# Cross attention on one NeuronCore: order of the score halves, a ring of three banks, closing steps and clearing spread

## The chip, the cores and the metric

The kernel runs on one core of one Trainium2 chip. The metric is the device time of one execution in microseconds. Each of the kernel's engines (TensorE, VectorE, ScalarE, GpSimd, and SyncE, written SP, which only issues DMAs) has its own instruction stream; they are ordered by semaphores alone.

## The reference

A decoder of two layers over x [8, 512, 256] with a context [8, 1601, 256], all float32. Six sublayers follow each other, each with a residual sum and a layer norm: windowed attention, cross attention, a mixture of experts, a memory layer, a second cross attention and a quantised feed-forward. The change touches the first cross attention alone, 16 heads of 16:

```python
def heads(x, W, b):
    y = x @ W.T + b
    return y.reshape(B, -1, NUM_HEADS, D_K).transpose(0, 2, 1, 3)
qh = heads(q, Wq, bq)
kh = heads(k, Wk, bk)
vh = heads(v, Wv, bv)
scores = jnp.einsum('bhqd,bhkd->bhqk', qh, kh) / jnp.sqrt(jnp.float32(D_K))
attn = jax.nn.softmax(scores, axis=-1)
out = jnp.einsum('bhqk,bhkd->bhqd', attn, vh)
out = out.transpose(0, 2, 1, 3).reshape(B, S, D_MODEL)
return out @ Wo.T + bo
...
x = _layernorm(x + _L0_xattn_ref(x, ctx_1024, ctx_1024, ...), axis=-1)
```

## The kernel before

`cross_attention` (L956) works in 32 units: 8 batches by 4 groups of 4 heads. q and k were projected before and lie in DRAM as three bfloat16 parts each; six products of parts, stacked on 96 partitions, give a score.

Each unit's scores are computed twice. The *first scores* (`first_scores`, L1132) have queries on partitions: per head and tile of 128 queries one row of 1601 keys, in two halves of 801 and 800 that use the two-bank PSUM tiles pA0 and pA1 in turn. Each half is two matmuls, and VectorE takes its maximum (`maxes`, L1270). 32 halves make a unit. Six small VectorE instructions (`split_max`, L1279) then join the halves and split the negated maximum into three bfloat16 parts. The *second scores* (`second_scores`, L1145) have keys on partitions: 13 key tiles (the last of 65 keys) by 4 heads, one matmul of 512 queries each, with the three parts of the maximum as three more rows of the contraction, so that the maximum is already subtracted. ScalarE takes the exponential (`exps`, L1229), and `times_v` (L1154) multiplies by V in float32, four heads side by side in the array, summing in pO over the 13 tiles; a column of ones gives the denominators. After a unit ScalarE copies pO (`copy_o`).

Second scores use two banks, pB0 and pB1, by the parity of the head, so one waits for the exponential two before. A single bank, misc, serves all else: the turning of the split maxima (`rows_pe`, `rows_act`: two groups of eight transposes, each copied by ScalarE straight into rows 96 to 98 of qx) and a batch's eight closing steps of `Tail` (L254): four `out` (output projection, evicted by VectorE with the residual sum and the statistics) and four `turn` (transposing the normalised rows, evicted by ScalarE). In between come the reciprocal of the denominators (`dve_invert`), their spreading through DRAM and the product on GpSimd (`pool_scale`), and `dve_normalize`.

The order is written out by hand. During unit u the first scores of unit u+1 are finished and those of u+2 begun: `HALVES_NEXT` and `HALVES_AFTER` give 3, 3, 3, 3, 2, 2, 2, 1, 2, 3, 3, 3, 2 halves in the 13 tiles. `ORDER_1` to `ORDER_3` say how halves, second scores and the previous tile's times-V alternate inside a tile. Closing steps of the batch before stand in the second unit of a batch, out in tiles 1 to 4 and turn in tiles 6 to 9; the maxima are turned in tiles 9 and 10; the reciprocal is at tile 3 of the first unit. `over_batches` writes batches 0 and 7 out and puts 1 to 6 into a loop of three rounds, two batches each, on every engine. SP loads a unit's q, k and v (14 DMAs) up to three units ahead and clears the 9.3 MB buffer `sent`, in four parts, during batch 0.

Of the kernel before, what the change touches and what calls it, by code (L numbers as in the profile page):

```python
# [16 lines left out]
P = 128  # L17
# [236 lines left out]
class Tail:  # L254
# [9 lines left out]
    def __init__(self, nc, ctx, g, sem, mem, d, bo, xT_out, heads=None, terms=None, factor=1.0, row=None,  # L264
                 final=None):
# [24 lines left out]
        self.misc = mem.ps("misc", [P, 512])  # L290
# [37 lines left out]
    def pe(self, pe, step, b, par, n):  # L328
        what, k = step
        self.wait_freed(pe, n - 1)  # L330
        if what == "out":
# [3 lines left out]
            for i, (lhsT, rhs) in enumerate(terms):  # L335
                mm = pe.matmul(self.misc[:, 0:D], lhsT, rhs, start=(i == 0), stop=(i == len(terms) - 1))
        else:
            pe.wait_ge(self.xn_ready, b * QT + k + 1)
            for c in range(KC):
                mm = pe.transpose(self.misc[:, c * P:(c + 1) * P], self.xn[:, k, c * P:(c + 1) * P],  # L340
                                  self.g.ident[:, :])
        mm.then_inc(self.misc_done, 1)

    def act(self, act, step, b, n):
        what, k = step
        if what == "turn":
            act.wait_ge(self.misc_done, n)
            if k == 0:
                act.wait_ge(self.xt_free, b + 1)
            act.activation(self.xt[:, :, k * P:(k + 1) * P],  # L350
                           self.misc[:, 0:D].rearrange("p (c t) -> p c t", c=KC), ACT.Copy).then_inc(self.freed, 1)

    def dve(self, dve, step, b, par, n):
        what, k = step
        if what == "turn":
            return
        dve.wait_ge(self.misc_done, n)
        if what == "out":
# [4 lines left out]
            if self.row is not None:  # L363
                dve.tensor_tensor(y, self.misc[:, 0:D], self.row, ALU.mult).then_inc(self.freed, 1)
# [4 lines left out]
            else:  # L369
                dve.scalar_tensor_tensor(out=y, in0=x, scalar=self.factor, in1=self.misc[:, 0:D],  # L370
# [585 lines left out]
def cross_attention(nc, g, d, q_parts, k_parts, v_in, xT_out, cleared_out):  # L956
# [11 lines left out]
    STEPS_B = KT * HPG  # L968
# [15 lines left out]
    def plan(b):  # L984
        first, last = isinstance(b, int) and b == 0, isinstance(b, int) and b == B - 1
        n = 2 if first else 2 + 2 * HG + (b - 1) * (2 * HG + len(TAIL_STEPS))
        out, i = {}, 0
        for hg in range(HG):
            for kt in range(KT):
                row = []  # L990
                if (hg, kt) in tail_at and not first:
                    row.append(tail_at[hg, kt])
                if kt in ROWS_AT and not (last and hg == HG - 1):
                    row.append(("rows", ROWS_AT.index(kt)))
                out[hg, kt] = []
                for step in row:
                    i += 1
                    out[hg, kt].append((step, n + i))
        return out

    after_last = 2 + 2 * U - 2 + (B - 1) * len(TAIL_STEPS)
    with ExitStack() as ctx:
        sem, mem = Sems(nc, ctx, "xa"), Mem(nc, ctx, "xa")
        t = Tail(nc, ctx, g, sem, mem, d, "L0_xattn_bo", xT_out, heads="L0_xattn")
# [4 lines left out]
        NP_ = 2 * HPG  # L1009
        probs = mem.sb("probs", [P, NP_, S])  # L1010
        half_max = mem.sb("half_max", [P, QT, HPG, 2])
        negmax = mem.sb("negmax", [P, 2, QT * HPG])
        max_parts = mem.sb("max_parts", [P, QT, HPG, MAXR], BF16)
# [12 lines left out]
        def unit_of(b, hg):  # L1026
            return b * HG + hg
# [24 lines left out]
        def _(sp):  # L1052
# [21 lines left out]
            def body(b, par, used):  # L1074
                for hg in range(HG):
                    to = later(b, hg, 2)
                    if exists(*to):
                        load(*to)
# [1795 lines left out]
```

## Time and profile before

| | us |
|---|---|
| median of 3 runs | 4278.07 (4277.4 to 4279.56) |
| the profiled execution | 4281.9 |
| its span | 4280.3 |
| TensorE busy in the span | 3502.6 (82%) |
| VectorE busy | 2356.4 (55%) |
| ScalarE busy | 1866.7 (44%) |
| groups of the stage: maxima, VectorE L1276, 1024 of 987 ns | 977.0 |
| exponentials, ScalarE L1238, 1664 of 596 ns | 921.6 |
| second scores, TensorE L1151, 1664 of 389 ns | 640.0 |
| first scores, TensorE L1141, 2048 of 346 ns | 540.4 |
| times V, TensorE L1163, 3328 of 606 ns, up to four at once | 510.3 |

The span is one profiled execution from its first to its last instruction. Busy times of matmuls hold their drain, so neighbours overlap and a group's sum can be more than its share of the span. Idle time before a group is put down to what released it. In a timeline, instructions of a kind that follow each other are one row, with their count, the start of the first and the length from there to the end of the last.

### The profile page before, as it was taken

What the parts mean: (1) busy time and instruction counts of PE and PEld (TensorE: products, weight loads), DVE (VectorE), ACT (ScalarE), POOL (GpSimd) and SP (SyncE); (2) the same over time, 40 slices, a digit from 0 to 9 for tenths busy, and PEclk for the clock granted to TensorE, in tenths of its full rate; (3) what the DMA queues carried; (4) which work ended last, traced back from release to release, by engine and by line L of the source; (5) the groups of instructions that cost most, each with busy time, mean ns of one, the idle gap of its engine ahead of it and who ended that gap; (6) DMA issues with size and microseconds to landing.
All of it is one profiled execution on the core that took longest, in us unless ns stands there. A gap on an engine that the chain in (4) does not pass through costs nothing. (4 is left out here: it accounts for less than half of the span.)

```text
span 4280.3 us, 61600 instructions
## 1 busy us (share of the span) xinstructions
PE 3502.6 (82%) x19866; PEld 1838.6 (43%) x19866; DVE 2356.4 (55%) x3830; ACT 1866.7 (44%) x3293; POOL 440.0 (10%) x478
## 2 busy tenths in 40 slices
PE   6999974877999999999999966399954799998453
PEld 3766652461233323332333315266632466666311
DVE  6334422637777767776777711144456565653586
ACT  3544432503666666666666641122221334333132
POOL 0011120020010101101010112500032000000001
PEclk8999987986999999999999986699976899999775
DMA  7434426565633443344333106211124021111100
GB/s 218 111 87 84 90 48 235 181 156 100 102 50 44 64 50 54 50 52 58 47 49 51 29 11 230 73 46 45 46 80 163 5 67 51 36 38 39 45 30 35
DMA packets 274529, 326.42 MB, mean 76 GB/s; under 512 B 79288, under 2 KB 228160, under 8 KB 271922
## 3 DMA queue, kind: packets, MB, share of 16 engines
q1 hardware_dynamic: 258994, 275.27, 28.9%
q0 software_dynamic: 15232, 47.20, 4.0%
q8 instruction: 179, 2.93, 0.3%
q14 instruction: 124, 1.02, 0.1%
HBM read 220.84 MB, written 100.66 MB: 75 GB/s over the span
## 5 line engine op out<-in xcount | busy, mean ns | idle before, releaser
L1276 DVE TENSOR_REDUCE xa_half_max<-xa_pA 128x1 f32<-128x801 f32 (+1 forms) x1024 | 977.0, 987 | 421.3 <-PE xa_pA L1141 373.4
L1238 ACT ACTIVATE xa_probs<-xa_pB 128x512 f32<-128x512 f32 (+1 forms) x1664 | 921.6, 596 | 493.7 <-PE xa_pB L1151 489.3
L1151 PE MATMUL xa_pB<-xa_qx,xa_kx 99*128 99x512 bf16 (+1 forms) x1664 | 640.0, 389 | 60.3 <-ACT xa_probs L1238 24.0
L1141 PE MATMUL xa_pA<-xa_kx,xa_qx 96*128 96x512 bf16 (+2 forms) x2048 | 540.4, 346 | 65.2 <-DVE xa_half_max L1276 35.7
L1163 PE MATMUL xa_pO<-xa_probs,xa_v 128*32 128x512 f32 (+1 forms) x3328 | 510.3, 606 | 4.3 <-issue 4.3
L1151 PEld LDWEIGHTS xa_pB<-xa_qx,xa_kx 99*128 99x128 bf16 (+1 forms) x1664 | 161.8, 98 | 675.3 <-ACT xa_probs L1238 437.8
L1141 PEld LDWEIGHTS xa_pA<-xa_kx,xa_qx 96*128 96x128 bf16 x2048 | 190.1, 100 | 229.9 <-DVE xa_half_max L1276 82.8
L1622 PE MATMUL et_p<-ek_w,et_xT 128*128 x568 | 258.2, 598 | 1.2 <-ACT et_xT L1660 1.1
L765 DVE TENSOR_REDUCE wa_negmax<-wa_pA 128x4 f32<-128x768 f32 x128 | 122.3, 958 | 245.0 <-PE wa_pA L603 242.2
L2049 PE MATMUL mx_pS<-mx_cn,mx_pT 128*128 128x256 f32 (+1 forms) x832 | 192.8, 390 | 13.8 <-ACT mx_probs L2171 13.8
L2029 PE MATMUL mx_pS<-mx_cT,mx_qk 128*128 128x512 f32 (+1 forms) x512 | 183.2, 510 | 7.0 <-ACT mx_qk L2118 7.0
L2049 PEld LDWEIGHTS mx_pS<-mx_cn,mx_pT 128*128 128x128 f32 (+1 forms) x832 | 160.8, 195 | 46.1 <-ACT mx_probs L2171 22.9
L1660 ACT ACTIVATE et_xT<-et_px 128x256 f32<-128x256 f32 x71 | 27.2, 383 | 341.0 <-PE et_px L1614 341.0
L701 ACT ACTIVATE wa_probs<-wa_pB 128x512 f32<-128x512 f32 (+1 forms) x256 | 142.0, 591 | 71.8 <-PE wa_pB L619 70.4
L1163 PEld LDWEIGHTS xa_pO<-xa_probs,xa_v 128*32 128x32 f32 (+1 forms) x3328 | 88.6, 108 | 170.7 <-ACT xa_probs L1238 92.0
L617 PE MATMUL wa_pB<-wa_qq,wa_kq 111*128 111x128 bf16 (+1 forms) x1024 | 149.8, 225 | 7.1 <-issue 7.1
L1622 PEld LDWEIGHTS et_p<-ek_w,et_xT 128*128 128x128 f32 x568 | 108.6, 192 | 109.1 <-issue 105.6
L1683 DVE TENSOR_TENSOR et_h<-et_p,ek_b 128x512 f32<-128x512 f32 x71 | 49.1, 692 | 182.5 <-PE et_p L1622 182.5
L619 PE MATMUL wa_pB<-identb,wa_mask 128*128 128x128 bf16 (+1 forms) x1024 | 147.9, 221 | 0.0
L2029 PEld LDWEIGHTS mx_pS<-mx_cT,mx_qk 128*128 128x128 f32 x512 | 90.6, 189 | 109.0 <-issue 108.4
L1185 ACT ACTIVATE xa_qx<-xa_misc 3x1024 bf16<-3x1024 bf16 x64 | 65.0, 1016 | 162.5 <-PE xa_misc L1178 161.0
L902 PE MATMUL pc_acc<-pc_cT,pc_wk 128*128 128x404 f32 x256 | 98.6, 531 | 44.8 <-DVE pc_rest L941 32.0
(321 smaller groups left out, 5127.3 us busy)
## 6 DMA issues: line engine op xcount, KB each, us to landing
xa_kx<-kx_parts SPq DMA_DIRECT2D x192, 200.1 KB, 7.4
kx_parts<-pc_parts SPq DMA_DIRECT2D x64, 303.0 KB, 3.1
wa_kq<-k_parts SPq DMA_DIRECT2D x192, 72.0 KB
mx_cT<-in_cT SPq DMA_DIRECT2D x8, 1601.0 KB
vx<-pc_vs SPq DMA_DIRECT2D x50, 256.0 KB
wa_qq<-q_parts SPq DMA_DIRECT2D x192, 64.0 KB
xa_qx<-qx_parts SPq DMA_DIRECT2D x192, 64.0 KB, 7.9
xa_v_raw<-vx SPq DMA_DIRECT2D x32, 384.0 KB
```

Source lines behind the costliest of these rows:

```text
L617: pe.matmul(out, kq[0:ROWS, hg, j, qt * P + lo:qt * P + hi], qq[0:ROWS, hg, j, qt * P:(qt + 1) * P], start=True, stop=False)
L619: mm = pe.matmul(out, mask[:, edge_of(qt), lo:hi], g.identb[:, :], start=False, stop=True)
L701: act.activation(probs[0:m, k % 2, i, :], pB[i][0:m, :], ACT.Exp).then_inc(exped, 1)
L765: dve.tensor_reduce(negmax[:, 0, qt * HPG:(qt + 1) * HPG].rearrange("p (a c) -> p a c", a=2), pA[qt % 2][:, :, 0:2 * WIN].rearrange("p a ( ...
L1141: mm = pe.matmul(pA[h][:, at - lo:at - lo + w], qx[0:SPLIT, hg, j, qt * P:(qt + 1) * P], kx[0:SPLIT, hg, j, at:at + w], start=True, stop=True)
L1151: pe.matmul(pB[j % 2][0:m, :], kx[0:ROWS_B, hg, j, kt * P:kt * P + m], qx[0:ROWS_B, hg, j, :], start=True, stop=True).then_inc(scored, 1)
L1163: mm = pe.matmul(pO[j * VT:(j + 1) * VT, :], v[0:m, hg, kt, j, :], probs[0:m, (n + u_par(hg) * HPG) % NP_, :], start=(kt == 0), stop=(kt = ...
L1238: act.activation(probs[0:m, at, :], pB[j % 2][0:m, :], ACT.Exp).then_inc(exped, 1)
L1276: dve.tensor_reduce(half_max[:, qt, j, h:h + 1], pA[h][:, 0:HALF[h + 1] - HALF[h]], AX.X, ALU.max, negate=True).then_inc(half_maxed, 1)
L1622: mm = pe.matmul(p[j % 2][:, :], xT[:, j % 2, c, :], w[:, bass.ds(e, 1), c, :].rearrange("p a h -> p (a h)"), start=(c == 0), stop=(c == K ...
L2029: mm = pe.matmul(pS[:, at:at + w], qk[:, c, q * P:(q + 1) * P], cT[:, b % 2, c, at:at + w], start=(c == 0), stop=(c == KC - 1))
L2049: mm = pe.matmul(pO, pT[0:m, kt, :], cn[0:m, unit // QT % 2, kt, :], start=(kt == 0), stop=(kt == KT - 1))
```

## The change

- The halves of a unit are dealt 3, 2, 3, 2, ... over the tiles (`FIRST`); inside a tile the order is second score 0, a half, second score 1, the middle half if there are three, second score 2, times V of the tile before, the last half, second score 3.
- misc is given up for a third pB bank. Second scores, the turning of maxima and the closing steps take the three banks in turn, in TensorE's order, and each waits for the release of the use three before (`wait_bank`).
- The split maxima are turned by one transpose of 48 columns, after tile 9; ScalarE copies the result to `max_rows`, and SP places it in qx with three DMAs, for which the unit's first second score waits (`place_rows`).
- The six instructions of the split stand behind six maxima in tiles 6 to 8 instead of in one run.
- The copy of the sums stands behind all four exponentials of tile 0 instead of behind two.
- out stands in tiles 1, 3, 5 and 11 of the second unit, the normalising in tile 1 of the third, turn in tiles 5, 7 and 11 of the third and 1 of the fourth, the reciprocal in tile 6 of the first.
- `sent` is cleared in 16 parts, one a unit from unit 4 on; the zeros come from VectorE instead of GpSimd.
- All eight batches are written out, with no loop.

```diff
@@ Tail @@
-        self.misc = mem.ps("misc", [P, 512])
+        if own_bank:
+            self.misc = mem.ps("misc", [P, 512])
...
-    def pe(self, pe, step, b, par, n):
+    def pe(self, pe, step, b, par, n, bank=None):
         what, k = step
-        self.wait_freed(pe, n - 1)
+        if bank is None:
+            self.wait_freed(pe, n - 1)
+        bank = self.misc if bank is None else bank
...
@@ cross_attention @@
-    HALVES_NEXT = [3, 3, 3, 3, 2, 2, 2] + [0] * (KT - 7)
-    HALVES_AFTER = [0] * 7 + [1, 2, 3, 3, 3, 2]
-    AHEAD = sum(HALVES_AFTER)
-    assert sum(HALVES_NEXT) + AHEAD == HALVES
-    F, N = "first", "second"
-    ORDER_3 = ((F, 0), "v", (N, 0), (F, 1), (N, 1), (F, 2), (N, 2), (N, 3))
-    ORDER_2 = ((N, 0), (F, 0), (N, 1), "v", (N, 2), (F, 1), (N, 3))
-    ORDER_1 = ((N, 0), (N, 1), "v", (N, 2), (F, 0), (N, 3))
-    ROWS_AT = (9, 10)
-
-    tail_at = {(1, 1 + i + (i >= QT)): step for i, step in enumerate(TAIL_STEPS)}
-    INVERT_AT, NORMALIZE_AT = (0, 3), (1, 1 + QT)
...
+    STEPS = KT * HPG
+    PARTS = MAXR * TILES
+    RING = 3
+    FIRST = [3, 2] * (KT // 2) + [2]
+    AHEAD = sum(FIRST[7:])
+    assert sum(FIRST) == HALVES
+    ROWS_AT, CLEARS = 9, 16
+    out_at = {(1, 1): 0, (1, 3): 1, (1, 5): 2, (1, 11): 3}
+    turn_at = {(2, 5): 0, (2, 7): 1, (2, 11): 2, (3, 1): 3}
+    INVERT_AT, NORMALIZE_AT = (0, 6), (2, 1)
...
+    use(("rows", 0))
+    for u in range(U):
+        for kt in range(KT):
+            for j in range(HPG):
+                use(("second", u, kt, j))
+            if closing(u, kt):
+                use(("close", *closing(u, kt)))
+            if kt == ROWS_AT and u + 1 < U:
+                use(("rows", u + 1))
+    for step in closes:
+        use(("close", B - 1, step))
...
-        pB = [mem.ps(f"pB{k}", [P, 512]) for k in range(2)]
+        pB = [mem.ps(f"pB{k}", [P, 512]) for k in range(RING)]
...
+        def wait_bank(pe, what):
+            n = number[what] - RING
+            if n < 0:
+                return
+            user = last_use[n]
+            if user[0] == "second":
+                pe.wait_ge(exped, exp_count(*user[1:]))
+            elif user[0] == "rows":
+                pe.wait_ge(rows_copied, user[1] + 1)
+            else:
+                t.wait_freed(pe, close_count(*user[1:]))
...
+            def place_rows(u):
+                sp.wait_ge(rows_copied, u + 1)
+                after(sp, scored, (u - HG + 1) * STEPS)
+                for i in range(MAXR):
+                    sp.dma_start(qx[SPLIT + i:SPLIT + i + 1, u % HG, :, :].rearrange("a j (q t) -> a (j q) t", t=P),
+                                 max_rows[i * TILES:(i + 1) * TILES, u % 2, :]).then_inc(rows_set, 16)
...
-            over_batches(sp, body)
-            sp.wait_ge(cleared, 16 * HG)
...
+            for u in range(U):
+                if u + 2 < U:
+                    load(u + 2)
+                if u + 1 < U:
+                    place_rows(u + 1)
+                if HG <= u < HG + CLEARS:
+                    clear(u - HG)
+            sp.wait_ge(cleared, 16 * CLEARS)
...
-            after(pe, exped, n - 1)
...
+            wait_bank(pe, what)
...
+        def rows_pe(pe, u):
+            pe.wait_ge(parts_ready, u + 1)
+            wait_bank(pe, ("rows", u))
+            pe.transpose(bank(("rows", u))[:, :].bitcast(BF16)[0:PARTS, 0:P],
+                         max_parts[:, :, :].rearrange("p i k -> p (i k)"), g.identb[:, :]).then_inc(rows_turned, 1)
+        def rows_act(act, u):
+            act.wait_ge(rows_turned, u + 1)
+            after(act, rows_set, (u - 1) * (16 * MAXR))
+            act.activation(max_rows[:, u % 2, :], bank(("rows", u))[:, :].bitcast(BF16)[0:PARTS, 0:P], ACT.Copy).then_inc(rows_copied, 1)
...
+            for u in range(U):
+                for kt in range(KT):
+                    halves = firsts(u, kt)
+                    second_scores(pe, u, kt, 0)
+                    for first in halves[0:1]:
+                        first_scores(pe, *first)
+                    second_scores(pe, u, kt, 1)
+                    for first in halves[1:len(halves) - 1]:
+                        first_scores(pe, *first)
+                    second_scores(pe, u, kt, 2)
+                    if kt >= 1:
+                        times_v(pe, u, kt - 1)
+                    elif u >= 1:
+                        times_v(pe, u - 1, KT - 1)
+                    for first in halves[1:][-1:]:
+                        first_scores(pe, *first)
+                    second_scores(pe, u, kt, 3)
+                    if closing(u, kt):
+                        b, step = closing(u, kt)
+                        wait_bank(pe, ("close", b, step))
+                        t.pe(pe, step, b, b % 2, close_count(b, step), bank(("close", b, step)))
+                    if kt == ROWS_AT and u + 1 < U:
+                        rows_pe(pe, u + 1)
...
+                    for nu, half in firsts(u, kt):
+                        maxes(nu, half)
+                        if half == HALVES - 1:
+                            split_max(nu, 0)
+                        elif half < CHAIN - 1 and nu == u + 2:
+                            split_max(nu - 1, half + 1)
```

`firsts(u, kt)` gives the halves that fall into a tile, up to 14 of unit u+2 among them.

## Rows read from the trace of the kernel before

**Rows 1.** Windows view, the stage; columns: window, length, busy PE, PEld, DVE, ACT, POOL, PEclk, DMA, GB/s.

```profile
1026.00:2526.00 1500.00, 1409.16 (x7721) 471.16 (x7721) 1023.20 (x1319) 1003.74 (x1785) 110.78 (x147) 0.99 0.37 50
```

**Rows 2.** Page, costliest groups; columns: xcount, busy, mean ns, idle before, releaser.

```profile
L1151 PEld LDWEIGHTS xa_pB<-xa_qx,xa_kx 99*128 99x128 bf16 (+1 forms) x1664 | 161.8, 98 | 675.3 <-ACT xa_probs L1238 437.8
```

**Rows 3.** Timeline of a two-half tile; columns: start, length, instruction, count, idle before.

```profile
1176.82 0.39 PE L1151 MATMUL xa_pB<-xa_qx,xa_kx 99*128 99x512 bf16 x1
...
1177.04 0.51 PE L1141 MATMUL xa_pA<-xa_kx,xa_qx 96*128 96x512 bf16 x2
...
1177.24 2.24 ACT L1238 ACTIVATE xa_probs<-xa_pB 128x512 f32<-128x512 f32 x4 [0.72 <-PE xa_pB L1151]
...
1177.39 0.90 PE L1151 MATMUL xa_pB<-xa_qx,xa_kx 99*128 99x512 bf16 x2
...
1177.59 2.07 DVE L1276 TENSOR_REDUCE xa_half_max<-xa_pA 128x1 f32<-128x800 f32 x2 [0.88 <-PE xa_pA L1141]
...
1177.89 0.10 PEld L1151 LDWEIGHTS xa_pB<-xa_qx,xa_kx 99*128 99x128 bf16 x1 [0.53 <-ACT xa_probs L1238]
...
1178.47 0.38 PE L1151 MATMUL xa_pB<-xa_qx,xa_kx 99*128 99x512 bf16 x1
...
1178.78 1.06 PE L1163 MATMUL xa_pO<-xa_probs,xa_v 128*32 128x512 f32 x8
...
1179.78 0.39 PE L1151 MATMUL xa_pB<-xa_qx,xa_kx 99*128 99x512 bf16 x1
```

**Rows 4.** Timeline of a three-half tile: its first second score and the next tile's.

```profile
1120.73 0.39 PE L1151 MATMUL xa_pB<-xa_qx,xa_kx 99*128 99x512 bf16 x1
...
1124.42 0.39 PE L1151 MATMUL xa_pB<-xa_qx,xa_kx 99*128 99x512 bf16 x1
```

**Rows 5.** Timeline of the last unit: second scores of two tiles.

```profile
2495.61 0.60 PE L1151 MATMUL xa_pB<-xa_qx,xa_kx 99*128 99x512 bf16 x2
...
2498.49 0.61 PE L1151 MATMUL xa_pB<-xa_qx,xa_kx 99*128 99x512 bf16 x2
```

**Rows 6.** Timeline of ScalarE: copies of the sums of units 2, 4, 5 and 6.

```profile
1162.74 0.59 ACT L1242 ACTIVATE xa_oT<-xa_pO 128x512 f32<-128x512 f32 x1
...
1252.47 0.60 ACT L1242 ACTIVATE xa_oT<-xa_pO 128x512 f32<-128x512 f32 x1
...
1305.26 0.60 ACT L1242 ACTIVATE xa_oT<-xa_pO 128x512 f32<-128x512 f32 x1
...
1349.96 0.60 ACT L1242 ACTIVATE xa_oT<-xa_pO 128x512 f32<-128x512 f32 x1
```

**Rows 7.** Timeline of TensorE's weight loads behind the loop's jump.

```profile
1585.26 0.13 PEld L1141 LDWEIGHTS xa_pA<-xa_kx,xa_qx 96*128 96x128 bf16 x2 [5.31 <-issue]
...
1591.82 0.38 PEld L1163 LDWEIGHTS xa_pO<-xa_probs,xa_v 128*32 128x32 f32 x8 [2.71 <-issue]
```

**Rows 8.** Timeline of one closing step, out: TensorE and VectorE.

```profile
1256.95 1.93 PE L336 MATMUL xa_misc<-xa_woP,xa_oT 128*128 128x256 f32 x8
...
1259.06 0.42 DVE L370 SCALAR_TENSOR_TENSOR xa_y<-x_tokens,xa_misc 128x256 f32<-128x256 f32 x1 [1.31 <-PE xa_misc L336]
...
1260.54 0.18 DVE L380 BATCH_NORM_AGGREGATE xa_mv<-xa_stats 128x2 f32<-128x6 f32 x1
```

**Rows 9.** Timeline of VectorE behind the first split of maxima.

```profile
1013.16 0.99 DVE L1276 TENSOR_REDUCE xa_half_max<-xa_pA 128x1 f32<-128x801 f32 x1 [4.15 <-PE xa_pA L1141]
```

**Rows 10.** Timeline of SP's queue: first and last of 14 issues of a load.

```profile
1204.39 0.32 SPq L1060 DMA_DIRECT2D xa_kx<-kx_parts  x1
...
1210.85 3.43 SPq L1068 DMA_DIRECT2D xa_v_raw<-vx  x1
```

**Rows 11.** Page, DMA issues: KB each, us to landing.

```profile
xa_qx<-qx_parts SPq DMA_DIRECT2D x192, 64.0 KB, 7.9
```

**Rows 12.** Timeline of GpSimd: spreading and multiplying the reciprocals.

```profile
1224.21 1.96 POOL L404 DMA_DIRECT2D xa_spread<-xa_inv_dram  x4 [1.78 <-DMA xa_inv_dram<-xa_inv]
...
1231.77 4.54 POOL L408 TENSOR_TENSOR xa_oT<-xa_oT,xa_spread 128x2048 f32<-128x2048 f32 x1 [5.60 <-DMA xa_spread<-xa_inv_dram]
```

More of the change, by code:

```diff
@@ L1001, in cross_attention, with closing @@
-    after_last = 2 + 2 * U - 2 + (B - 1) * len(TAIL_STEPS)
+    STEPS = KT * HPG
[8 more added lines that the diff above has]
+    INVERT_AT, NORMALIZE_AT = (0, 6), (2, 1)
+    def closing(u, kt):
+        b, at = u // HG - 1, (u % HG, kt)
+        if b >= 0 and at in out_at:
+            return b, ("out", out_at[at])
+        if b >= 0 and at in turn_at:
+            return b, ("turn", turn_at[at])
+        return None
@@ new lines, in firsts, with use @@
+    def firsts(u, kt):
+        n = (u + 1) * HALVES + AHEAD + sum(FIRST[:kt])
+        return [(k // HALVES, k % HALVES) for k in range(n, n + FIRST[kt]) if k < U * HALVES]
+    closes = [("out", q) for q in range(QT)] + [("turn", q) for q in range(QT)]
+    last_use, number = [], {}
+    def use(what):
+        number[what] = len(last_use)
+        last_use.append(what)
+    use(("rows", 0))
[7 more added lines that the diff above has]
+                use(("rows", u + 1))
@@ L1026, in unit_of @@
-        def unit_of(b, hg):
-            return b * HG + hg
-        def later(b, hg, k):
-            return (b + (hg + k) // HG, (hg + k) % HG)
-        def exists(b, hg):
-            return not (isinstance(b, int) and b >= B)
-        def halves_at(b, hg, kt):
-            out = []
-            for k, counts, before in ((1, HALVES_NEXT, AHEAD), (2, HALVES_AFTER, 0)):
-                to = later(b, hg, k)
-                if exists(*to):
-                    n = before + sum(counts[:kt])
-                    out += [(*to, half) for half in range(n, n + counts[kt])]
-            return out
@@ L1046, in turned_count, with bank, exp_count @@
-        def turned_count(b):
-            p = plan(b)
-            return [n for row in p.values() for step, n in row if step == ("turn", QT - 1)][0]
+        def bank(what):
+            return pB[number[what] % RING]
+        def exp_count(u, kt, j):
+            return u * STEPS + kt * HPG + j + 1
+        def wait_bank(pe, what):
[9 more added lines that the diff above has]
+                t.wait_freed(pe, close_count(*user[1:]))
@@ L1266, in _, with maxes @@
+            copy_o(U - 1)
+            for step in closes:
+                t.act(act, step, B - 1, close_count(B - 1, step), bank(("close", B - 1, step)))
         @block.vector
         def _(dve):
+            dve.memset(nothing[:, :], 0.0).then_inc(nothing_set, 1)
             t.wait_loaded(dve)
-            def maxes(b, hg, half):
-                u, tile, h = unit_of(b, hg), half // 2, half % 2
-                j, qt = tile // QT, tile % QT
+            def maxes(u, half):
+                tile, h = half // 2, half % 2
```

347 lines of the change are left out of this document (128 added, 219 removed).

## The prediction

> **What bounds the kernel now.** The stage that changes, from its first second score to its last exponential, runs 1026 to 2526 us, and the windows view shows TensorE busy for 1409 of those 1500 us at a granted clock of 0.99, VectorE and ScalarE for about two thirds [rows 1]. That looks like a TensorE limit, but "busy" holds the drain of each matmul. Next come the groups: TensorE's loading of second-score weights sat idle 675 us, 438 of them until an exponential freed its bank, while ScalarE, which computes those exponentials, was itself busy for only 1004 us of the 1500 [rows 1, 2]. Two engines that wait for each other across two banks are a loop, not a load. Last, the timeline of one key tile gives the loop's pieces. I write N for a second score, F for a half of first scores, V for the four heads' times-V, A for a key tile with three F, B for one with two.
>
> From the start-to-start distances of one B tile [rows 3]: N to F 0.22, F to next 0.35, N to V 0.31, V to next 1.00 us; an exponential starts 0.42 after its N, follows another by 0.56, and its bank is free 0.65 after its start (1177.24 to 1177.89); a maximum starts 0.55 after its F and takes 0.99 [rows 3, 9]; its bank comes free some 0.05 later, as a bank does after an exponential (1177.24 + 0.60 to 1177.89). N to N is 0.22, since two in a row show 0.60 with one of 0.39 [rows 3, 5]. The B tile lasts 2.96 (1176.82 to 1179.78); TensorE's own steps in it are 4 N, 2 F, one V: 2.67. The rest is the wait of 0.5 in front of the third score named by its row. An A tile lasts 3.70 against 3.01 of own steps [rows 4], and in the last unit, without any F, a tile still takes 2.88 against 1.97 [rows 5]: the two banks alone hold it. A unit of 13 tiles takes 44.7 us, one with closing steps 52.8 [rows 6].
>
> **The steady unit after.** Tiles go A, B six times and then one B. I walk a pair with these distances, each N waiting for the exponential three before it. A: N0 0, F0 0.22, N1 0.57. F1 would follow at 0.79, but it needs the maximum of the B tile's last F, which started 0.57 before N0: its maximum runs from -0.02 to 0.97, so F1 starts at 1.02. N2 1.37, V 1.68, F2 2.68, N3 3.03. B: N0 3.25, F0 3.47, N1 3.82; N2 could go at 4.04, but its bank holds A's N3: 3.03 + 0.42 + 0.65 = 4.10. V 4.41, F1 5.41, N3 5.76, next A 5.98. The exponentials keep up: four ready every 3 us need 4 x 0.56. So a pair takes 5.98 against 3.70 + 2.96 = 6.66 now. TensorE's own steps are 5.69 of it, so the old wait is nearly gone, and what is late next is TensorE itself. A B tile behind a B tile takes 2.73. Unit: 6 x 5.98 + 2.73 = 38.6.
>
> To this come, per unit: the turn of the split maxima (one transpose with a bank of the ring) 0.3, less than the two groups of eight transposes that now stand in tiles 9 and 10 and are part of the 44.7; the copy of the sums, now behind all four exponentials of tile 0 instead of behind the second: it starts at 3.45 + 0.56 = 4.01 and releases V of tile 1 at 4.66, not 4.41, so 0.25; the six small split instructions on VectorE, 0.2 us each, spread behind maxima: VectorE needs 2.5 maxima x 0.99 per 3.0 us tile, so its idle time hides them; without that cover they would cost 1.2. I add 0.1 for unevenness: 39.25. Gain 44.7 - 39.25 = 5.45, for 30 units 163.5. The last unit but one has F in its first seven tiles only: 7/13 of 5.45 plus six tiles at the last unit's gain. There N2 waits for the exponential of the previous N3 (0.65), then V, N3, exponential: 0.65 + 0.31 + 1.00 + 0.42 = 2.38 instead of 2.88, so 0.5 a tile: 2.9 + 3.0 = 5.9. Last unit 13 x 0.5 = 6.5.
>
> **The loops' back edges.** All eight batches are written out, where batches 1 to 6 stood in a loop of two. At the jump back TensorE sits 5.31 and then 2.71 us with nothing that the profile shows as releaser ("issue") [rows 7]: 8.0 idle, plus an estimated 1.6 to refill the chain of engines (0.42 + 0.56 + 0.65 from above), 9.6 a jump, two jumps, 19.2. The boundary from batch 0 to batch 1, which is no jump, shows no such gap: two units over it take 89.7, or 44.9 each [rows 6]. The Trainium skill (Runtime: NRT & Kernel Launch, "Instruction fetch mechanics") says that a taken branch outside the fetched pages stops the sequential prefetch and must fetch first; by it the 19.2 go and the longer straight program costs nothing. If the stall belonged to the change of batch, whatever the code, it would stay and the time would be 19 us higher. The trace has it only at the jump, which agrees with the page.
>
> **Closing steps.** Seven units have them inside; now they add 52.8 - 44.7 = 8.1. After: an "out" is eight matmuls, 1.93 us with the last one's tail, so 1.73 between neighbours [rows 8]. Its evicting chain on VectorE lasts 1.66 (1259.06 to 1260.72) and starts about when the next tile's N0 does; that tile's first maximum comes at 2.1 instead of 0.77, and F2 must wait for it to 3.16 instead of 2.45: 0.5 more over the pair, while the 0.23 wait of F1 disappears. 2.0 to 2.2 each, four of them 8.8. A "turn" (two transposes, one more use of the ring) 0.25, four: 1.0. Four normalising instructions in front of a maximum 0.65. The reciprocal, moved from tile 3 to tile 6, delays only F with slack. Sum 10.5, so 2.4 x 7 = 17 is lost: what before fell into waits now falls on a busy TensorE. The scaled sums come later, too: the reciprocal stands at tile 6, some 21 us into the unit, and from it to the end of the product on GpSimd it is about 16 us (the spreading DMAs begin at 1224.21, 3 us behind it, and the product ends at 1236.31) [rows 12]; out at tile 1 of the next unit comes at about 45, 8 us later.
>
> **Ends.** Start: VectorE stands 4.15 us between the last split and the next maximum [rows 9], for 16 transposes and a copy of 1 us between them; one transpose leaves 1.1: 3. At the end the three banks let an out or a turn run while the one before is evicted (0.6 us from the last matmul's end to the end of the reading, 1258.88 to 1259.48): 3. The clearing, 16 small pieces instead of 4, and the zeroing moved from GpSimd to VectorE cost nothing: SP has most of a unit for them and VectorE waits for a load there anyway.
>
> **The added wait.** The rows of maxima go through ScalarE's copy, then three DMAs on SP, and N0 of the next unit waits for them, with all of TensorE's queue behind it. From the end of tile 9 there are 3.25 + 2.73 + 2.73 = 8.7 us. The chain: copy 0.3, three issues of 0.3 to 0.4, landing. No such DMA is in the trace; the nearest small one, the storing of the reciprocals, lands in 1.8 us [rows 12], the qx loads of 64 KB in 7.9 [rows 11]. So 3.3 to 9.4 us; I take 1.8, since 12 KB is nearer to it, and zero cost. On SP, a load stands in front of each of them, 14 issues over 10 us [rows 10], but it was released a whole unit earlier, behind the previous rows; its own first use is eleven tiles later. GpSimd placing V sits behind the closing steps to tile 1 of the fourth unit; SP needs that at tile 9.
>
> **The sum.** 3 + 163.5 + 5.9 + 6.5 + 19.2 + 3 - 17 = 184. The profiled execution took 4281.9 (span 4280.3); 4098. It is 3.8 above the median of the timed runs, 4278.1: I forecast 4094.
>
> **Rivals.**
> (1) More waits of the kind of F1. Two banks of first scores are kept, and a delay of VectorE reaches F two later. For it: maxima are still released late by F, and VectorE's chain has 2.43 of 2.99 us a tile. If the pair is 6.3 and the closing cost stays, a unit is 41.5: 30 x 2.25 = 67 more, 4162.
> (2) The third bank does nothing, only the order helps: A stays 3.70, B 2.96: 6 x 3.70 + 7 x 2.96 = 42.9, with rows and copy 43.3. Gain 1.4 x 30 + 19 + 6 - 17 = 50: 4228. Against it: the row of the third score names an exponential two back.
> (3) Slower: the rows come late. Where a load's 10 us of issues stood between the copy and the row DMAs, with landing 7.9, the chain would be 19.4 against 8.7: 10.7 x 31 = 332, giving 4426. It decides from 5.9 us of lateness (184/31). By the order of SP's instructions it needs a load held back by a unit.
> (4) The clock. It is at 0.99 over the stage with these waits in it [rows 1]. If more cycling of banks brought it down to half, a pair's 5.69 of steps would double; for a tenth of the stage that is 0.1 x 31 x 37 = 115, 4209. The Trainium skill (TensorE: Matmul & The Clock Gate, "A second HAM failure mode: psum-queue depth-cycling") says that such micro-idles make the clock swing; by it 4209, by the row 4094. The row speaks against it.
>
> **Chances and range.** Forecast 0.72, (1) 0.16, (2) 0.06, (3) 0.04, (4) 0.02. Below the forecast the bound is TensorE's own steps: 5.69 a pair and closing at 1.73 an out, 4094 - 31 x 1.8 = 4038; above it rival (1). The range is 4048 to 4165. What can be told from no change is 0.2%, 8.6 us: faster 0.95, same 0.01, slower 0.04.
>
> **What would show it.** Distances between copies of the sums near 39.3 and, with closing, 50; N's wait for exponentials gone from the top of the waits; no 5 us gap at a jump; F1 of A tiles waiting about 0.2 for a maximum; row DMAs landing in 2 us, with no wait at N0. It is wrong if units are over 41, if the clock in the stage is below 0.98, or if N0 waits for DMA.

## The result and the profile after

| | before | after |
|---|---|---|
| median of 4 runs each, us | 4277.73 (4275.68 to 4279.56) | 4077.45 (4074.07 to 4081.39) |
| the profiled execution | 4281.9 | 4081.4 |
| its span | 4280.3 | 4079.0 |
| first to last second score | 1498.2 | 1303.6 |
| mean granted clock over the span | 0.905 | 0.904 |

The ratio is 0.9531 (95% interval 0.9517 to 0.9544): faster by 4.7%, with the time 17 us below the forecast of 4094 and inside the range. The changed kernel, run again later (e0 below), gave 0.953 (0.9515 to 0.9545).

The windows view of the stage, with the columns of [rows 1]:

```profile
1021.00:2326.00 1305.00, 1270.65 (x7260) 424.78 (x7258) 1000.26 (x1320) 905.44 (x1754) 113.14 (x151) 1.00 0.46 63
```

VectorE and ScalarE have as much to do as before and do it in 195 us less. TensorE is busy for 97% of the stage, at full clock. The costliest groups of the page, to be laid beside [rows 2], say whom it still waits for:

```profile
L1267 DVE TENSOR_REDUCE xa_half_max<-xa_pA 128x1 f32<-128x801 f32 (+1 forms) x1024 | 973.5, 986 | 260.6 <-PE xa_pA L1156 215.9
...
L1156 PEld LDWEIGHTS xa_pA<-xa_kx,xa_qx 96*128 96x128 bf16 x2048 | 150.2, 98 | 583.0 <-DVE xa_half_max L1267 417.4
L1166 PEld LDWEIGHTS xa_pB<-xa_qx,xa_kx 99*128 99x128 bf16 (+1 forms) x1664 | 164.5, 100 | 229.5 <-ACT xa_probs L1245 102.4
```

The loading of second-score weights waited 438 us for exponentials before, and 102 now. The first scores (L1156) took over the first place: 417 us until a maximum was done. Most of this is weight loading that merely can't run ahead: TensorE's matmuls of that line have only 67 us of idle time in front of them. The timeline of TensorE over one A and one B tile, to be compared with [rows 3, 4], shows it:

```profile
1124.22 0.60 PE L1166 MATMUL xa_pB<-xa_qx,xa_kx 99*128 99x512 bf16 x2
1124.65 0.50 PE L1156 MATMUL xa_pA<-xa_kx,xa_qx 96*128 96x512 bf16 x2
1124.99 0.38 PE L1166 MATMUL xa_pB<-xa_qx,xa_kx 99*128 99x512 bf16 x1
1125.47 0.52 PE L1156 MATMUL xa_pA<-xa_kx,xa_qx 96*128 96x512 bf16 x2
1125.82 0.38 PE L1166 MATMUL xa_pB<-xa_qx,xa_kx 99*128 99x512 bf16 x1
1126.13 1.06 PE L1180 MATMUL xa_pO<-xa_probs,xa_v 128*32 128x512 f32 x8
1127.13 0.51 PE L1156 MATMUL xa_pA<-xa_kx,xa_qx 96*128 96x512 bf16 x2
1127.48 0.60 PE L1166 MATMUL xa_pB<-xa_qx,xa_kx 99*128 99x512 bf16 x2
...
1130.22 0.38 PE L1166 MATMUL xa_pB<-xa_qx,xa_kx 99*128 99x512 bf16 x1
```

Each pair "x2" of L1166 is N3 of one tile and N0 of the next. The A tile lasts 3.26 (1124.22 to 1127.48), the B tile 2.74. Inside A there is one gap: the middle half starts 0.48 behind N1 (1124.99 to 1125.47), where a half follows a second score by 0.22 elsewhere. That is the wait of F1 for a maximum, 0.26, which the walk put at 0.23. N2 follows 0.35 behind F1, without a wait.

The copies of the sums on ScalarE bound the units, as in [rows 6]. The first two stand around a plain unit, the last three around a unit with closing steps and the unit behind it:

```profile
1104.16 0.59 ACT L1236 ACTIVATE xa_oT<-xa_pO 128x512 f32<-128x512 f32 x1
1143.18 0.59 ACT L1236 ACTIVATE xa_oT<-xa_pO 128x512 f32<-128x512 f32 x1
...
1221.38 0.59 ACT L1236 ACTIVATE xa_oT<-xa_pO 128x512 f32<-128x512 f32 x1
1268.42 0.59 ACT L1236 ACTIVATE xa_oT<-xa_pO 128x512 f32<-128x512 f32 x1
1308.37 0.59 ACT L1236 ACTIVATE xa_oT<-xa_pO 128x512 f32<-128x512 f32 x1
```

A plain unit takes 39.02, the one with the four outs 47.0, the next, with the normalising and three turns, 39.9. No unit stands out at the old jumps.

The rows' path, from the transpose to SP's three DMAs (SPq is SP's queue):

```profile
1130.53 0.24 PE L1187 MATMUL xa_pB<-identb,xa_max_parts 128*48 128x128 bf16 x1
1131.13 0.26 ACT L1193 ACTIVATE xa_max_rows<-xa_pB 48x128 bf16<-48x128 bf16 x1
1131.41 1.77 SPq L1090 DMA_DIRECT2D xa_qx<-xa_max_rows  x3
```

From issue to landing these DMAs take 1.8 us at the median and 3.6 at the longest. The rows are there some 4 us after the transpose, 5 us before the N0 that wants them (about 1139.2); no N0 waits for a DMA.

### The profile page after: what moved, and what is told of

The parts are those of the page before. It is cut to its first block and busy times, and to the rows that moved or that the text cites. A ratio compares the mean times of both kernels' runs of the same rounds, so it can differ in the third digit from the quotient of the medians.

```text
span 4079.0 us, 55583 instructions
## 1 busy us (share of the span) xinstructions
PE 3365.5 (83%) x19386; PEld 1793.7 (44%) x19386; DVE 2331.9 (57%) x3831; ACT 1766.4 (43%) x3261; POOL 440.3 (11%) x477
## 5 line engine op out<-in xcount | busy, mean ns | idle before, releaser
L1245 ACT ACTIVATE xa_probs<-xa_pB 128x512 f32<-128x512 f32 (+1 forms) x1664 | 887.8, 600 | 412.0 <-PE xa_pB L1166 409.0
L1156 PE MATMUL xa_pA<-xa_kx,xa_qx 96*128 96x512 bf16 (+2 forms) x2048 | 539.6, 346 | 67.4 <-DVE xa_half_max L1267 38.1
L1166 PE MATMUL xa_pB<-xa_qx,xa_kx 99*128 99x512 bf16 (+1 forms) x1664 | 558.4, 382 | 4.8 <-ACT xa_probs L1245 4.8
L1180 PE MATMUL xa_pO<-xa_probs,xa_v 128*32 128x512 f32 (+1 forms) x3328 | 443.9, 604 | 4.4
L1156 PEld LDWEIGHTS xa_pA<-xa_kx,xa_qx 96*128 96x128 bf16 x2048 | 150.2, 98 | 583.0 <-DVE xa_half_max L1267 417.4
L1166 PEld LDWEIGHTS xa_pB<-xa_qx,xa_kx 99*128 99x128 bf16 (+1 forms) x1664 | 164.5, 100 | 229.5 <-ACT xa_probs L1245 102.4
L1616 PE MATMUL et_py<-ek_w,et_hT 128*128 x568 | 134.5, 380 | 0.8 <-DVE et_y L1674 0.8
L2335 DVE TENSOR_REDUCE mx_negmax<-mx_pS 128x1 f32<-128x1601 f32 x32 | 58.4, 1825 | 133.0 <-PE mx_pS L2007 132.6
```

The lines of the kernel that those rows point to most:

```text
L1156: mm = pe.matmul(pA[h][:, at - lo:at - lo + w], qx[0:SPLIT, hg, j, qt * P:(qt + 1) * P], kx[0:SPLIT, hg, j, at:at + w], start=True, stop=True)
L1166: pe.matmul(bank(what)[0:m, :], kx[0:ROWS_B, hg, j, kt * P:kt * P + m], qx[0:ROWS_B, hg, j, :], start=True, stop=True).then_inc(scored, 1)
L1180: mm = pe.matmul(pO[j * VT:(j + 1) * VT, :], v[0:m, u % HG, kt, j, :], probs[0:m, slot_of(u, kt, j), :], start=(kt == 0), stop=(kt == KT - ...
L1245: act.activation(probs[0:m, slot_of(u, kt, j), :], bank(("second", u, kt, j))[0:m, :], ACT.Exp).then_inc(exped, 1)
L1616: mm = pe.matmul(py[:, 0:D], hT[:, j % 2, c, :], w2[:, bass.ds(e, 1), c, :].rearrange("p a n -> p (a n)"), start=(c == 0), stop=(c == HC - 1))
```

## The experiments

Times are medians, and ratios are to the kernel before on the same chip. Where the run-up to the stage differs between kernels (it varied by 5 us where nothing in it was changed), the length from the first to the last second score is the sharper measure; I call it the stage: 1498.2 before, 1303.6 after.

**e0, the changed kernel itself, and e9, the old dealing of halves over the tiles.**

```diff
-    FIRST = [3, 2] * (KT // 2) + [2]
+    FIRST = [3, 3, 3, 3, 2, 2, 2, 1, 2, 3, 3, 3, 2]
```

> The changed kernel as it is, beside the others on the same chip. Ratio 0.953 as measured: 4077.

> The changed kernel with the halves dealt over the 13 tiles as before (3, 3, 3, 3, 2, 2, 2, 1, 2, 3, 3, 3, 2). Theory: a tile of three lasts 3.26 whatever stands before it, one of two 2.74, the one of one 2.4: unit 0.2 longer, some us more for splits that end later: 4085 (4077 to 4095). Rival, runs of three halves overload VectorE or the two banks of first scores (3 x 0.99 = 2.97 of 3.26 us leaves little): 3.5 a tile in the runs, 31 x 1.5 = 46, 4123.

Measured: e0 4078.45, 0.953 (0.9515 to 0.9545), stage 1303.4. e9 4082.12, 0.9533 (0.9518 to 0.9548), stage 1301.5. Dealing threes and twos in turn is worth nothing that can be told, as expected; a tile of three halves takes 3.26 and one of two 2.74 in either dealing. (This holds with the ring and the new order; the dealing was not tried without them.)

**e1, two banks with the new order; e2, three banks with the old order; e3, both old.** This is the test between "the ring pays" and rival (2), "only the order helps".

```diff
 e1:  second scores take banks 0 and 1 in turn, all other uses bank 2
+            k = 2
+            if what[0] == "second":
+                k = seconds[0] % 2
+                seconds[0] += 1
 e2:  the orders inside a tile are those of before
+                    order_3 = ((F, 0), "v", (N, 0), (F, 1), (N, 1), (F, 2), (N, 2), (N, 3))
+                    order_2 = ((N, 0), (F, 0), (N, 1), "v", (N, 2), (F, 1), (N, 3))
```

> The changed kernel, but second scores use two banks in turn as before and the third bank serves only closing steps and the turning of maxima. Theory (walk with the distances of the tiles): each second score is released 1.07 us behind the one two before; the A tile (three halves) holds N1 at 0.85 instead of 0.57 and ends at 3.30, the B tile holds N1 and ends at 6.25, so a pair takes 6.25 against 6.00 and a B behind a B 2.93. The unit goes from 39.07 to about 40.6, the last unit without first scores from 2.40 a tile back to 2.88: 4077 + 55 = 4132 (4120 to 4145). Rival, the ring is what pays: tiles go back to 3.70 and 2.96, unit 43, +130, about 4205.

> The changed kernel with its three banks and its 3, 2 dealing, but inside a tile the order of before (half, times-V, then second scores in a tile of three; times-V behind the second of four second scores in a tile of two). Theory: only the exponential of the previous tile's last second score holds times-V; A 3.41, B 2.67, pair 6.08; the copy of the sums is later against times-V of tile 1, 0.3 more a unit. 4077 + 20 + 9 = 4106 (4095 to 4120). Rival, the order is what pays: A near 3.70, pair 6.5 or more, unit +3, about 4170.

> Both undone: two banks for second scores and the old order inside a tile, in the otherwise changed kernel. Theory: A 3.70, B 2.96 as in the trace of before, unit 43.1, last unit +6: about 4200 (4185 to 4215). That is more than the sum of the two undone alone (55 + 29 = 84 against 125), since either one alone breaks the loop of the two banks. Rival, the two effects add: 4077 + 84 = 4161.

Measured: e1 4208.85, 0.9834 (0.9813 to 0.9856); e2 4137.18, 0.9663 (0.9643 to 0.9683); e3 4214.63, 0.9846 (0.9827 to 0.9865). The stages, and the pair of an A and a B tile:

| | three banks | two banks |
|---|---|---|
| new order | 1303.6, pair 6.00 | 1430.1, pair 6.53 |
| old order | 1362.2, pair 6.28 | 1438.2, pair 6.70 |

The ring is worth 126 us with the new order and 76 with the old; the order is worth 59 us with the ring and 8 without it. Rival (2) is refuted: it had the ring at zero. The two aren't additive: with two banks the order has almost nothing to close.

Only e3 fell into its range, and for a reason that its expectation had the wrong way round. It expected both undone to cost more than the sum of each alone (125 against 84); measured, each alone costs 126 and 59 of stage, both 135, which is less than the sum. Taking the bank away does nearly all of it. e2 was 31 us above its forecast of 4106 and outside its range, with a pair of 6.28 where 6.08 was walked: in its old order the loads of second scores still wait 302 us for exponentials, against 102 in the changed kernel. Where in the tile the walk of e2 lost them was not worked out.

e1 was 77 us above its forecast of 4132. It lies beside its rival (4205, "the ring is what pays"), though not with that rival's tiles of 3.70 and 2.96: the A tile takes 3.30, as walked, and the B tile 3.23 instead of 2.95. The timeline of ScalarE and of the weight loads in a B tile of e1 shows why:

```profile
1129.94 2.17 ACT L1251 ACTIVATE xa_probs<-xa_pB 128x512 f32<-128x512 f32 x4 [1.06 <-PE xa_pB L1172]
1130.59 0.10 PEld L1172 LDWEIGHTS xa_pB<-xa_qx,xa_kx 99*128 99x128 bf16 x1 [0.53 <-ACT xa_probs L1251]
1131.08 0.10 PEld L1172 LDWEIGHTS xa_pB<-xa_qx,xa_kx 99*128 99x128 bf16 x1 [0.39 <-ACT xa_probs L1251]
```

I had let each exponential start 0.42 behind its own score. But N3 of one tile and N0 of the next are issued 0.22 apart, and ScalarE takes four exponentials in 2.17. N0's starts only when N3's has given up the engine, 0.5 later, and so the bank that N2 wants comes free 0.65 behind that: N1's load stands 0.53 for the bank of N3, N2's 0.39 for N0's. In e1 the loads of L1172 wait 355.8 us for exponentials, against 102.4 in the changed kernel. With three banks the walk of the prediction, which leaves out the same queueing, came out right to 0.02 a pair.

**e4, the kernel before with its batches written out.**

```diff
+    def over_batches(eng, body):
+        for b in range(B):
+            body(b, b % 2, b // 2)
```

> The kernel before with all eight batches of the cross attention written out, nothing else changed. Theory: the two stalls at the loop's jump go, 9.6 us each: 4278 - 19 = 4259 (4255 to 4263), unit lengths otherwise as before, 44.7. Rival, the stall belongs to the change of batch or the longer program costs as much in fetching: 4278.

Measured: 4252.78, 0.9939 (0.9918 to 0.9961), stage 1472.9, or 25.3 shorter: 2 us beyond the range, and no stall at the change of batch, which refutes its rival. The four units around the two jumps lose 4.7 to 5.2 us each, together 19.5, against the 19.2 of the prediction. The remaining 6 us are small change of 0.1 to 0.8 in the other units of the loop's body.

**e5, the middle half later; e11, the same for both kinds of tile.** Since F1 waits 0.26 for a maximum, I put N2 in front of it.

```diff
+                    order_3 = ((N, 0), (F, 0), (N, 1), (N, 2), (F, 1), "v", (F, 2), (N, 3))
 e11 besides:
+                    order_2 = ((N, 0), (F, 0), (N, 1), (N, 2), (F, 1), "v", (N, 3))
```

> The changed kernel, with the middle half of a tile of three behind second score 2 instead of in front of it, where it waits for a maximum of the tile before. Theory: TensorE waits 0.2 us a pair for that maximum now, and N2 can fill it (its bank is free at 0.86); A goes from 3.26 to 3.08, B stays 2.74, six pairs a unit, 31 units: 4077 - 34 = 4043 (4035 to 4052). Rival: the half behind N2 pushes times-V and N3 back, and N3's exponential holds the next tile, so A stays 3.26: 4077.

> The changed kernel with the middle half of a tile of three behind second score 2, and in a tile of two the last half in front of times-V instead of behind it. The distances around times-V are the same either way (0.22 + 0.44 + 1.00 against 0.31 + 1.00 + 0.35). Theory: in tile 1 the half fills the 0.2 us for which times-V waits for the copy of the sums, so tile 1 goes from 2.95 to 2.74 on top of the 18 us that the first move gave: 4077 - 18 - 6 = 4053 (4045 to 4062). Rival: the earlier half only shifts the wait, 4060.

Measured: e5 4062.64, 0.9494 (0.9476 to 0.9512), stage 1285.0: 18.6 shorter where 34 was expected, and outside the range. The A tile came down from 3.26 to 3.08 as expected, but only in five of the six of a plain unit (not in tile 10), and not in those behind a closing step. e11 4051.53, 0.9466 (0.9449 to 0.9483), stage 1275.5: 27 us below e0 beside it, and the fastest of all. The windows view of its stage:

```profile
1019.00:2295.00 1276.00, 1260.79 (x7256) 416.18 (x7255) 992.67 (x1320) 889.71 (x1753) 113.63 (x151) 1.00 0.47 64
```

TensorE is busy for 98.8% of it. The pair is 5.82, in the middle of the unit, where TensorE's own steps were put at 5.69. The second move pays in tile 1, a B tile behind the copy of the sums, as expected: 2.95 before the move, 2.74 after. It also takes tile 2 of a batch's third unit, behind the normalising, from 3.79 to 3.09, which the expectation doesn't have.

**e6, closing steps in a run; e7, the split in a run.** These put back the other spreadings of the change.

```diff
 e6:
-    out_at = {(1, 1): 0, (1, 3): 1, (1, 5): 2, (1, 11): 3}
-    turn_at = {(2, 5): 0, (2, 7): 1, (2, 11): 2, (3, 1): 3}
-    INVERT_AT, NORMALIZE_AT = (0, 6), (2, 1)
+    out_at = {(1, 1): 0, (1, 2): 1, (1, 3): 2, (1, 4): 3}
+    turn_at = {(1, 6): 0, (1, 7): 1, (1, 8): 2, (1, 9): 3}
+    INVERT_AT, NORMALIZE_AT = (0, 6), (1, 5)
 e7:  all behind the unit's last maximum
+                            for i in range(CHAIN):
+                                split_max(nu, i)
```

> The changed kernel with the closing steps where they stood before (out in tiles 1 to 4 and turn in tiles 6 to 9 of the second unit, normalising in tile 5), the reciprocal left in tile 6 of the first unit. Theory: an out costs its 1.73 on TensorE plus up to 0.3 for VectorE's chain wherever it stands, a turn 0.2; closing adds 8.5 to 10 us a batch as now (8.7): 4077 +- 8. Rival, that the spreading is needed on the busy TensorE: 3 us more a batch, 4098.

> The changed kernel with the six small split instructions in one run behind the last maximum of a unit, in tile 6. Theory: the run of 1.4 us moves the maxima of tile 7 so that the middle half of tile 8 waits 0.3 longer: 31 x 0.3 = 10, 4087 (4080 to 4095). As the prediction put it, VectorE's idle time hides them whatever their place: 4077. Rival, all of the run is bare: 31 x 1.4 = 43, 4120.

Measured: e6 4076.08, 0.953 (0.9511 to 0.955), stage 1304.1, as expected: the four units of a batch take 165.4 together, where the spread version takes 165.2. No difference that can be told. e7 4117.17, 0.962 (0.9603 to 0.9636), stage 1341.2: 37.6 slower. My forecast of 4087 (4080 to 4095) missed it, and so did the prediction's 4077; the rival that has all of the run bare, 4120, is near. On average it is 1.2 a unit (37.6 / 31), the figure that the prediction gave for the split without its cover, but of other parts: 0.9 to 1.1 in most units and 1.5 in a batch's first, where the reciprocal stands in front of the run. TensorE's timeline of e7 behind the run of split instructions:

```profile
1123.47 0.51 PE L1156 MATMUL xa_pA<-xa_kx,xa_qx 96*128 96x512 bf16 x2 [0.72 <-DVE xa_half_max L1267]
1123.82 0.38 PE L1166 MATMUL xa_pB<-xa_qx,xa_kx 99*128 99x512 bf16 x1
1124.37 0.52 PE L1156 MATMUL xa_pA<-xa_kx,xa_qx 96*128 96x512 bf16 x2 [0.17 <-DVE xa_half_max L1267]
```

A run of 1.6 us on VectorE delays two maxima in a row, and with two banks of first scores the F two behind each waits for it: 0.72 and 0.17. In two of the first units, a wait of 1.45 and one of 1.80 us are followed by a few us at a lower clock, which adds another 1.6 and 1.9. Spread over six maxima, the same instructions cost nothing that can be seen. So of the two spreadings the one on VectorE pays 37 us, and the one of closing steps nothing.

**e8, the rows late.** The transpose stands behind tile 12 instead of tile 9, so that the next N0 must wait for the rows: rival (3), made to happen.

```diff
-    ROWS_AT, CLEARS = 9, 16
+    ROWS_AT, CLEARS = 12, 16
```

> The changed kernel with the turning of the maxima behind tile 12 instead of tile 9, so that nothing lies between it and the first second score of the next unit. Theory: the chain of copy 0.3, three DMA issues 1.8 and landing 1.8 to 2.0 is 4.2 us and is then bare: 31 x 4.0 = 124, 4201 (4170 to 4240), clock still near 1; so at tile 9 there are 4 us to spare. Rival, it is already nearly late at tile 9 (8.7 us): the whole 8.7 would show, 4345.

Measured: 4314.62, 1.0088 (1.0071 to 1.0105), stage 1540.3: 114 us above the forecast, which had the wait right and the clock wrong ("still near 1"). TensorE's timeline, and two windows of it, at the wait and behind it:

```profile
1100.29 0.24 PE L1187 MATMUL xa_pB<-identb,xa_max_parts 128*48 128x128 bf16 x1
1104.17 0.61 PE L1166 MATMUL xa_pB<-xa_qx,xa_kx 99*128 99x512 bf16 x1 [3.65 <-DMA xa_qx<-xa_max_rows]
1104.58 0.87 PE L1156 MATMUL xa_pA<-xa_kx,xa_qx 96*128 96x512 bf16 x2
...
1114.78 0.51 PE L1156 MATMUL xa_pA<-xa_kx,xa_qx 96*128 96x512 bf16 x2
```

```profile
1104.00:1118.00 14.00, 13.74 (x53) 3.74 (x54) 6.95 (x8) 6.57 (x12) 0.00 (x0) 0.63 1.08 123
1118.00:1145.00 27.00, 26.64 (x155) 8.29 (x153) 21.63 (x29) 19.25 (x37) 1.00 (x2) 1.00 0.09 13
```

The chain from transpose to N0 is 3.88 us, all of it now exposed: 117.8 us of waits in 31 places, 3.8 each. But the stage grew by 236.7, 7.6 a unit. The rest is the clock: behind the wait a half takes 0.87 where it takes 0.51, that is, TensorE runs at 1.2 instead of 2.4 GHz, for some 10 us (1104.17 to 1114.3), and the granted clock of that window is 0.63. Tile 0 takes 5.67 instead of 3.26 and tile 1 4.72 instead of 2.95: 4.2 us more without such a wait in them.

**e10, the reciprocal early.** It stands at tile 3 of a batch's first unit, as before, instead of at tile 6.

```diff
-    INVERT_AT, NORMALIZE_AT = (0, 6), (2, 1)
+    INVERT_AT, NORMALIZE_AT = (0, 3), (2, 1)
```

> The changed kernel with the reciprocal in tile 3 of the first unit as before. The trace of the changed kernel has the moving of the denominators issued at 1191.5 to 1193.5, 13 us into the unit, because SP loads V only behind the rows of maxima and GpSimd places V first; the reciprocal stood at the end of tile 3, 12 us in. Theory: VectorE, which waits for the denominators with all maxima behind it, stalls some 4 to 7 us in the first unit of seven batches, of which TensorE's slack of two halves hides 1 to 2: 7 x 4 = 28, 4105 (4090 to 4130). Rival, as the prediction had it, only slack is touched: 4077.

Measured: 4157.69, 0.9711 (0.9688 to 0.9733), stage 1382.8: 79 us slower than the changed kernel, where 28 was expected. The waits of VectorE, one wait of TensorE, and the window behind it:

```profile
DVE xa_inv L393 <- DMA xa_den<-xa_oT: 34.7, 7, 6.4
```

```profile
1196.13 0.85 PE L1156 MATMUL xa_pA<-xa_kx,xa_qx 96*128 96x512 bf16 x2 [4.00 <-DVE xa_half_max L1267]
```

```profile
1194.00:1208.00 14.00, 11.78 (x53) 3.50 (x54) 10.01 (x12) 6.41 (x12) 4.82 (x6) 0.76 0.35 79
```

The reciprocal waits 5.0 us on average (34.7 / 7) for the denominators' DMA, with all maxima behind it; TensorE waits for these maxima, and again the clock falls to 1.2 GHz. The first unit of a batch takes 48.8 to 51.6 instead of 39.17, about twice the wait. GpSimd's timeline in the changed kernel shows where the denominators come from:

```profile
1189.83 0.83 POOL L1127 COPY xa_v<-xa_v_raw 128x768 f32<-128x768 f32 x1 [37.93 <-DMA xa_v_raw<-vx]
...
1191.54 1.95 POOL L400 DMA_DIRECT2D xa_den<-xa_oT  x4 [0.72 <-POOL xa_v L1129]
```

Their DMA is issued 13 us into the unit (which begins at 1178.3), behind the placing of V, for which GpSimd had waited 37.93 us. Tile 3 begins 9.5 us into the unit, tile 6 about 18; the changed kernel's reciprocal starts at 1200.85 and waits for nothing. In the kernel before, with the reciprocal at tile 3 as well, the same DMA was issued 1 us into the unit, whose first second score stands at 1206.24:

```profile
1207.22 1.95 POOL L395 DMA_DIRECT2D xa_den<-xa_oT  x4 [29.07 <-ACT xa_oT L1242]
```

There GpSimd had placed V at 1177, 30 us earlier. The delay is thus a cost of `place_rows`: SP now issues a load only behind the three row DMAs of a unit, so V lands later, and GpSimd, whose own order is unchanged, places V before it fetches the denominators.

## Why the prediction was right

**The steady unit: right.** Pair 5.98 predicted, 6.00 measured; A 3.25 and 3.26, B 2.73 and 2.74; unit 39.25 and 39.12 on average. Against it stand 44.9 before (the average; I took 44.7, near the shortest), so the term is 30 x 5.8 = 174 instead of 163.5. That is the largest miss among the terms, together with the closing steps. More than half of it is the reading of the kernel before; the rest is in the prices around the walk, not in the walk: the turn of the maxima was given 0.3 and costs 0.04 (tiles 9 and 10 take 3.00 and 3.04 instead of 2.74 and 3.26), since its use of TensorE lies in the time that F1 would wait for anyway.

Along the runs the 194.6 us of the stage split so: writing the batches out 25.3 (before to e4), all other edits without ring and order 34.7 (e4 to e3), ring and order together 134.6 (e3 to after), of which the ring alone 76. The prediction took the third bank to be what matters and the order to close what is left. Both are borne out, and its rival (2) with 4228 isn't. The 34.7 us of the other edits were not taken apart: by e6 and e9 the places of the closing steps and the dealing make no difference, and by e7 the spreading of the split does, but all three were tried with the ring alone, and the turning by one transpose and the later copy of the sums had no run of their own.

**Closing steps: over-sized.** 10.5 a batch was predicted, 8.75 is measured, against 7.7 before, so some 7 us are lost instead of 17. The step that was mis-sized is the price of an out, 2.2 in the sum, four times. VectorE's chain of an out ends at 1227.24, the next tile's maxima follow without a pause, and TensorE waits 0.45 once:

```profile
1227.06 0.18 DVE L385 BATCH_NORM_AGGREGATE xa_mv<-xa_stats 128x2 f32<-128x6 f32 x1
1227.27 3.68 DVE L1267 TENSOR_REDUCE xa_half_max<-xa_pA 128x1 f32<-128x800 f32 x4
...
1228.32 0.52 PE L1156 MATMUL xa_pA<-xa_kx,xa_qx 96*128 96x512 bf16 x2 [0.45 <-DVE xa_half_max L1267]
```

The A tile behind the out takes 3.53 instead of 3.26, so an out costs 1.73 (as predicted) + 0.27 = 2.0, the lower end of the 2.0 to 2.2 that was written down: its first maximum starts 1.90 behind N0 instead of 2.1. The fourth out, at tile 11, has a B tile behind it and costs 1.64. A turn in front of an A tile costs 0.04, the one at tile 11 0.28, together 0.4 instead of 1.0, the normalising 0.53 instead of 0.65.

**The jumps: right in the sum, wrong in one piece.** 19.2 predicted, 19.5 in the four units at the jumps. But the 1.6 a jump that I took for refilling the engines' chain falls into a stretch of lower clock, which the prediction didn't have, and the trace of before shows it. How much of the 1.6 each of the two makes wasn't measured. TensorE behind the jump of [rows 7]:

```profile
1585.26 0.85 PE L1141 MATMUL xa_pA<-xa_kx,xa_qx 96*128 96x512 bf16 x2 [4.41 <-issue]
...
1596.23 0.51 PE L1141 MATMUL xa_pA<-xa_kx,xa_qx 96*128 96x512 bf16 x2
```

Halves take 0.85 to 0.88 until 1595, at 1.2 GHz, and 0.51 from 1596.23 on. Had I read these two lines, rival (3) could have been priced with the clock in it. Straight code costs nothing that can be seen in the other units. The Trainium skill (Runtime: NRT & Kernel Launch, "Instruction fetch mechanics") says that a taken branch to code outside the fetched pages has to fetch it before the engine goes on. e4 agrees, with 25.3 us for two jumps and the loop's small change, and so does the trace of before: it has six transfers of instructions between 1577 and 1593, around the jump, and one in the 17 us ahead of it.

**The ends.** Start: VectorE's pause behind the split fell from 4.15 to 1.23 us, so 2.9 where 3 was said:

```profile
1009.01 13.49 DVE L1267 TENSOR_REDUCE xa_half_max<-xa_pA 128x1 f32<-128x801 f32 x14 [1.23 <-PE xa_pA L1156]
```

The end, from the last second score to the storing of the last rows, went from 44.2 to 38.0: 6.2 instead of 3. The last two units gave 3.5 and 5.3 for 5.9 and 6.5. What follows in the program, where nothing was changed, took 4.7 us longer in the one profiled execution than in the other. So the 17 us between forecast and time are some 10 from the steady unit, 10 from the closing steps and 3 from the end, less 4 in the last two units and this 4.7; another 2 come from the run-up, which began the stage 5.3 us earlier and not only 2.9.

**The added wait: right, and with a margin known now.** A landing of 1.8 us was taken and 1.8 measured. The slack is 5 us, and e8 shows the price beyond it. Rival (3) was priced at the wait alone; the wait of 3.8 us on this path costs twice its length. By e8's ratio (7.6 of loss for 3.8 of wait), an estimate for other lengths, it would have decided from some 3 us of lateness, not from the 5.9 that I named.

**The reciprocal: luck.** The prediction called its move to tile 6 harmless and left it there. e10 shows that it is worth 79 us. The denominators' chain isn't in the prediction's walk at all. The step that failed is the one on SP's queue: a load behind the row DMAs was called harmless, since "its own first use is eleven tiles later". GpSimd places V before it fetches the denominators, and so their DMA went from 1 us into the unit to 13.3 to 16.3. The shorter unit adds only 2 us to that (the end of tile 3 stands at 12 instead of 14). At tile 6, 22.6 us in, nothing waits. Had the change left the reciprocal where it was, as e10 does, the time would have been 4158, at the slow edge of the range.

**Rivals (1) and (4).** F waits for maxima have become the first place, as rival (1) had it, but at 0.26 an A tile, where the walk has 0.23, and not at 0.32 a pair more than the walk. (Rival (1)'s unit of 41.5 doesn't follow from its pair of 6.3: 39.25 + 6 x 0.32 is 41.2, so its time should have been 4152.) The clock (4): 1.00 over the stage, with three banks of second scores in turn, 1664 times. The Trainium skill (TensorE: Matmul & The Clock Gate, "A second HAM failure mode: psum-queue depth-cycling") says that in another kernel the short idle times of such cycling made the clock swing; this trace doesn't show it, and neither does e1's, where the loads wait 356 us for exponentials in 812 waits, with the clock at 1.00 over its stage as well, but for one dip of 3.4 us in its last unit.

## What to carry to other kernels

Where two engines both show idle time, walk one period with start-to-start distances from the trace, every bank with its use before, and the engine's own queue too: e1's number failed on that last point. Before choosing an order, give the resource that the loop turns on one more copy; the order paid after that (59 us) and hardly without (8). When an instruction is put into a queue, follow what now stands behind it to its last user (here from the row DMAs over V to the denominators), and go through every latency whose result is used at a counted place in the unit, because a wait of some 4 us on TensorE's path cost 8 here.

## What the runs showed of the hardware

One wait of TensorE of 3.65 us in a unit of some 47 us was followed by some 10 us at 1.2 GHz (e8: a half in 0.87 instead of 0.51 us, granted clock 0.63 in the window), at 31 places: 3.8 us of wait and as much again of slower work. A wait of 4.00 us in e10 did the same (granted clock 0.76 in its window). The 4.41 us at a jump of the kernel before is a third case. The short waits of the stage after (498 of the weight loads for a maximum, the longest 1.4 us; its matmuls never waited more than 0.5 us there) left the clock at 1.00. In between, the length of the wait alone doesn't decide. In e7 the matmuls wait 1.45 us for a maximum in six units; five of these leave the clock at 1.00 (1204 to 1211 us, for one), and behind the sixth it is 0.76 over 1543 to 1550 us, as it falls behind a wait of 1.80 us at 1885. Why one of six equal waits is followed by the lower clock, no run here shows.
